# Moving the sums of weight quarters from GpSimd to VectorE, with a new PSUM bank for Ax and two small start-up steps placed later

**Profiler page.** One profiled execution on the slowest core, in us unless ns is written; L12 is line 12 of the kernel. 1 busy time (PEld: TensorE's weight loads), 2 busy tenths in 40 slices (PEclk: granted clock), 3 DMA queues, 4 the chain that ended last, 5 costly groups with the idle time before them and its releaser, 6 DMA issues.

```text
span 1756.3 us, 22046 instructions
## 1 busy us (share of the span) xinstructions
PE 1729.2 (98%) x8710; PEld 1481.6 (84%) x8710; DVE 1001.0 (57%) x1215; ACT 667.1 (38%) x841; POOL 117.1 (7%) x102
## 2 busy tenths in 40 slices
PE   8989999999999999999999999999999999999998
PEld 7978887888788889999999888888888888888887
DVE  7567776752544478776775543454545544464443
ACT  6656665662322267555552211232223211121110
POOL 0053444200000000000000000000000000000000
PEclk9799999999999999999999999999999999999999
DMA  8788787643665657766675665567767798887664
GB/s 236 215 282 291 268 290 267 209 135 102 228 241 198 226 188 286 273 234 239 246 257 188 242 237 203 209 206 253 232 210 234 267 334 306 302 319 266 235 242 159
DMA packets 184591, 419.61 MB, mean 239 GB/s; under 512 B 58980, under 2 KB 94660, under 8 KB 179848
## 3 DMA queue, kind: packets, MB, share of 16 engines
q1 hardware_dynamic: 174408, 381.35, 63.9%
q0 software_dynamic: 9216, 33.56, 5.2%
q10 hardware_dynamic: 864, 3.29, 0.6%
HBM read 272.11 MB, written 146.03 MB: 238 GB/s over the span
## 4 chain that ended last, share of the span: by engine, by line
PE 94%; DVE 4%; issue 1%; DMA 1%; ACT 0%; SPq 0%; DVEq 0%; ACTq 0%
PE acc L1309 68%; PE cps L1221 16%; PE cps L1257 4%; PE acc L1241 3%; DVE x_q L899 2%; PE acc L1288 1%; PE cps L1270 1%; PE cps L1265 0%; DVE x_lo L906 0%; PE cps L1288 0%; DMA gate_sb<-in_L_ffn_gate 0%; DVE g L912 0%; DMA st<-in_L_ffn_kernel 0%; ACT x_q L680 0%; DVE a_parts L967 0%
## 5 line engine op out<-in xcount | busy, mean ns | idle before, releaser
L1309 PE MATMUL acc<-w_hi,y_t 128*128 128x512 f32 x3584 | 995.7, 392 | 0.0
L1309 PEld LDWEIGHTS acc<-w_hi,y_t 128*128 128x128 f32 x3584 | 666.8, 188 | 134.9 <-issue 1.6
L1309 PE MATMUL acc<-w_lo,y_t 128*128 128x512 f32 x1792 | 554.1, 390 | 0.0
L1309 PEld LDWEIGHTS acc<-w_lo,y_t 128*128 128x128 f32 x1792 | 337.4, 188 | 71.7
L680 ACT COPY x_q<-x_raw 32x512 f32<-32x512 f32 x248 | 267.9, 1080 | 19.2 <-DVE x_lo L906 12.1
L1221 PE MATMUL cps<-cw_hi,x_hi 128*128 128x384 f32 (+2 forms) x768 | 231.3, 301 | 2.5 <-DVE x_lo L1056 2.0
L1000 DVE TENSOR_TENSOR g<-acc,g 128x1024 f32<-128x1024 f32 x96 | 117.2, 1222 | 201.8 <-PE acc L1241 116.3
L1221 PE MATMUL cps<-cw_lo,x_hi 128*128 128x384 f32 (+2 forms) x768 | 231.1, 301 | 0.0
L1221 PE MATMUL cps<-cw_hi,x_lo 128*128 128x384 f32 (+2 forms) x768 | 230.3, 300 | 0.0
L709 ACT CAST y_t<-g 128x1024 fp32r<-128x1024 f32 x96 | 101.2, 1054 | 336.5 <-PE acc L1309 302.0
L899 DVE COPY x_q<-x_raw 32x512 f32<-32x512 f32 x248 | 184.0, 742 | 6.7 <-DMA x_raw<-in_x 2.8
(11 more groups left out here) (104 smaller groups left out, 995.4 us busy)
## 6 DMA issues: line engine op xcount, KB each, us to landing
g<-A SPq DMA_DIRECT2D x80, 512.0 KB, 4.8
g<-U SPq DMA_DIRECT2D x80, 512.0 KB, 6.3
A<-g SPq DMA_DIRECT2D x64, 512.0 KB, 4.8
g<-in_x SPq DMA_DIRECT2D x64, 512.0 KB, 6.3
out<-g SPq DMA_DIRECT2D x64, 512.0 KB, 3.4
x_raw<-in_x SPq DMA_DIRECT2D x31, 1024.0 KB, 5.3
U<-g SPq DMA_DIRECT2D x48, 512.0 KB, 3.5
g<-in_L_ffn_kernel POOLq DMA_DIRECT2D x32, 512.0 KB, 8.2
```

The source lines that it names most:

```text
L1309: ins = T.matmul(acc[:, b, m, :], y_buf[b][:, c, part, :], wt[:, k % SLOTS, m * 512:(m + 1) * 512], start=(c == 0 and part == 0 and wt is ...
```

**Timings so far.**

| what | us |
|---|---|
| measured time, median of 3 runs (lowest to highest) | 1753.19 (1752.99 to 1755.68) |
| time of the profiled execution | 1758.09 |
| its span | 1756.3 |
| TensorE (PE) busy | 1729.2 (98%) |
| VectorE (DVE) busy | 1001.0 (57%) |
| ScalarE (ACT) busy | 667.1 (38%) |
| GpSimd (POOL) busy | 117.1 (7%) |

**Task.**

```
def reference(x, cond, conv_bias, conv_w, c_weight, gate, W, ffn_bias,
              lora_A, lora_B, lora_As, lora_Bs):
    # x (32, 128, 2048); conv_w (128, 32, 9), 4 groups; W (2048, 2048); 8 gates over 16 LoRAs of rank 32
    y = conv1d(x, conv_w, groups=4, pad=4) + (cond @ c_weight.T)[:, :, None] + conv_bias[None, :, None]
    base = y @ W + ffn_bias
    A_eff = einsum('bn,nri->bri', gate, lora_A)
    B_eff = einsum('bn,nor->bor', gate, lora_B)
    yb = y.reshape(8, 512, 2048)
    delta = einsum('bor,btr->bto', B_eff, einsum('bri,bti->btr', A_eff, yb))
    delta += einsum('or,btr->bto', lora_Bs, einsum('ri,bti->btr', lora_As, yb))
    return x + base + delta.reshape(base.shape)
```

**Change tried.** VectorE now computes the four combined quarters (the new function `form`), in halves that stand at the end of turns 1 to 13: a whole set in each of turns 1 to 3, half a set in each turn after. GpSimd only issues their loads and stores. Ax moves from bank 3 to bank 2 of `cps`, which is that of the first group convolved, and its wait is for that group's evacuation; the shared lora_B takes bank 3. At the start, the gate's copy on VectorE stands after the copies for the context product, the gate's TensorE instruction behind the first convolved group, and the 16 transposes of the shared lora_A behind the second.

```diff
--- before.py
+++ after.py
@@ -43,6 +43,7 @@
 AX_PHASES = (0, 1, 3, 4)
 EARLY_SPLIT = {5: 0, 8: 1, 11: 2}
 STAGE_AT = {2: (0,), 3: (1,), 4: (2, 3), 6: (4,), 9: (5,), 12: (6,)}
+FORM_AT = {u: ((u - 1, 0), (u - 1, 1)) for u in range(1, 4)} | {u: ((u // 2 + 1, u % 2),) for u in range(4, 14)}
 
 
 TAPS_OF = [(2, 1, 1, 0, 12, 0), (5, 0, 2, 0, 4, 12), (3, 2, 1, 0, 12, 4), (1, 0, 1, 4, 12, 0), (4, 3, 1, 0, 8, 8),
@@ -125,7 +126,7 @@
         a11_buf = [g[:, 2 + b] for b in range(2)]
         s1_buf = g[:, 4]
         s2_buf = b_raw[:]
-        ax_ps = cps[:, 3, 0:2 * P]
+        ax_ps = cps[:, 2, 0:2 * P]
         ax_words = ax_hl[:].bitcast(F32)
         axd_words = axd_hl[:].bitcast(F32)
         cw_strip = [w[:].rearrange("p g d m -> p g (d m)") for w in (cw_hi, cw_lo)]
@@ -646,18 +647,9 @@
                     pool.wait_ge(form_out, 64 * j)
                 for i, quarter in enumerate((B11, B12, B21, B22)):
                     V.dma_start(g[:, 2 + i], quarter[j]).then_inc(form_in, 16)
-                pool.wait_ge(form_in, 64 * (j + 1))
-                V.tensor_tensor(g[:, 5], g[:, 5], g[:, 3], ALU.subtract).then_inc(form_done, 1)
-                V.tensor_tensor(g[:, 3], g[:, 3], g[:, 2], ALU.subtract).then_inc(form_done, 1)
-                pool.wait_ge(form_done, 4 * j + 2)
-                V.dma_start(T7_d[j], g[:, 5]).then_inc(form_out, 16)
-                V.tensor_tensor(g[:, 2], g[:, 5], g[:, 2], ALU.add).then_inc(form_done, 1)
-                V.dma_start(T5_d[j], g[:, 3]).then_inc(form_out, 16)
-                pool.wait_ge(form_done, 4 * j + 3)
-                V.dma_start(T6_d[j], g[:, 2]).then_inc(form_out, 16)
-                V.tensor_tensor(g[:, 4], g[:, 4], g[:, 2], ALU.subtract).then_inc(form_done, 1)
-                pool.wait_ge(form_done, 4 * j + 4)
-                V.dma_start(T4_d[j], g[:, 4]).then_inc(form_out, 16)
+                for i, (buf, dst) in enumerate(((5, T7_d), (3, T5_d), (2, T6_d), (4, T4_d))):
+                    pool.wait_ge(form_done, 4 * j + i + 1)
+                    V.dma_start(dst[j], g[:, buf]).then_inc(form_out, 16)
 
         @block.scalar
         def _(act):
@@ -855,7 +847,7 @@
                     copy_turn(u)
                 if u == NP - 1:
                     act.wait_ge(bs_done, 1)
-                    A.copy(Bs_out, cps[:, 2, :]).then_inc(bs_copied, 1)
+                    A.copy(Bs_out, cps[:, 3, :]).then_inc(bs_copied, 1)
                 if u in (NP - 1, 5 * NP):
                     bias_hi(0 if u == NP - 1 else 1)
                 if f in (1, 4):
@@ -953,6 +945,18 @@
                 dve.wait_ge(other_in[b], 16 * (diff_index(u) // 2 + 1))
                 V.tensor_tensor(y_in_buf[b], y_in_buf[b], other[b], ALU.subtract).then_inc(diff_ready, 1)
 
+            def form(j, half):
+
+                if half == 0:
+                    dve.wait_ge(form_in, 64 * (j + 1))
+                    V.tensor_tensor(g[:, 5], g[:, 5], g[:, 3], ALU.subtract).then_inc(form_done, 1)
+                    V.tensor_tensor(g[:, 3], g[:, 3], g[:, 2], ALU.subtract).then_inc(form_done, 1)
+                else:
+                    dve.wait_ge(form_done, 4 * j + 2)
+                    V.tensor_tensor(g[:, 2], g[:, 5], g[:, 2], ALU.add).then_inc(form_done, 1)
+                    dve.wait_ge(form_done, 4 * j + 3)
+                    V.tensor_tensor(g[:, 4], g[:, 4], g[:, 2], ALU.subtract).then_inc(form_done, 1)
+
             def y_lo(u):
                 f, b = u // NP, u % 2
                 src = g[:, 0] if f == 0 else s2_buf if f == 2 else y_in_buf[b]
@@ -1034,9 +1038,6 @@
             V.tensor_copy(wpad[:, 3:3 + TAPS, :], wraw).then_inc(wpad_ready, 1)
             dve.wait_ge(id_ready, 2)
             V.tensor_reduce(rep[:], ident[:].rearrange("p (a r) -> p r a", r=R8), AX_X, ALU.add).then_inc(rep_ready, 1)
-            dve.wait_ge(small_in, 16 * 4)
-            V.tensor_copy(gate_exp.rearrange("b (n r) -> b n r", r=R8),
-                          gate_sb[:].unsqueeze(2).to_broadcast([NB, NL, R8])).then_inc(gexp_ready, 1)
             for d in range(3):
                 dve.wait_ge(cw_hi_ready, d + 1)
                 V.tensor_tensor(cw_lo[:, :, 2 - d].rearrange("p g (s o) -> p s g o", s=S4),
@@ -1076,18 +1077,20 @@
             dve.wait_ge(ctxt_done, 1)
             V.tensor_copy(cwT, acc[:, 0, 0, 0:CH]).then_inc(ctxt_ready, 1)
             V.tensor_copy(condT, acc[:, 0, 0, CH:CH + NS]).then_inc(ctxt_ready, 1)
+            V.tensor_copy(gate_exp.rearrange("b (n r) -> b n r", r=R8),
+                          gate_sb[:].unsqueeze(2).to_broadcast([NB, NL, R8])).then_inc(gexp_ready, 1)
+            rearrange_0(2, (0, 1, 2))
+            split_0(1)
+            dve.wait_ge(ctx_done, 1)
+            V.tensor_tensor(ctx_sum, acc[0:NS, 1, 0, 0:CH], bias_bc, ALU.add).then_inc(ctx_ready, 1)
+            rearrange_0(3, (0, 1))
+            split_0(2)
             dve.wait_ge(gcol_done, 1)
             V.tensor_copy(gate_col[:], acc[:, 0, 1, 0:NB]).then_inc(gcol_ready, 1)
             dve.wait_ge(gcol_ready, 1)
             dve.wait_ge(rep_ready, 1)
             V.tensor_tensor(G[:], gate_col[:].unsqueeze(2).to_broadcast([P, NB, R8]),
                             rep[:].unsqueeze(1).to_broadcast([P, NB, R8]), ALU.mult).then_inc(g_ready, 1)
-            rearrange_0(2, (0, 1, 2))
-            split_0(1)
-            rearrange_0(3, (0, 1))
-            split_0(2)
-            dve.wait_ge(ctx_done, 1)
-            V.tensor_tensor(ctx_sum, acc[0:NS, 1, 0, 0:CH], bias_bc, ALU.add).then_inc(ctx_ready, 1)
             split_0(3)
             dve.wait_ge(as_done, 1)
             V.tensor_copy(as_sb[:].rearrange("p h k r -> p (h k r)"), acc[:, 1, 1, :]).then_inc(as_copied, 1)
@@ -1175,6 +1178,8 @@
                     sum_ax(u)
                 if u < NP:
                     copy_mixed_B(u)
+                for j, half in FORM_AT.get(u, ()):
+                    form(j, half)
                 if u in (NP - 1, 5 * NP):
                     bias_lo(0 if u == NP - 1 else 1)
                 if f + 1 < 7 and p in EARLY_SPLIT:
@@ -1209,11 +1214,11 @@
                             pe.wait_ge(amix_dve, 2)
                         if i == 1 and v >= 2:
                             pe.wait_ge(bt_ready, v - 1)
-                        if i == 2 and v >= 3:
+                        if i == 0 and v >= 3:
                             pe.wait_ge(ax_ready, v - 1)
                         if i == 3 and v >= 2:
                             pe.wait_ge(bmix_copied, v - 1)
-                    elif v in (NP, NP + 1) and i == 2:
+                    elif v in (NP, NP + 1) and i == 0:
                         pe.wait_ge(ax_ready, NP + v - 1)
                     n = 0
                     for _, row, col, k0, k1, t0 in TAPS_OF:
@@ -1226,6 +1231,15 @@
 
                         pe.wait_ge(ctxt_ready, 2)
                         T.matmul(acc[0:NS, 1, 0, 0:CH], condT, cwT, start=True, stop=True).then_inc(ctx_done, 1)
+                        pe.wait_ge(gexp_ready, 1)
+                        T.matmul(acc[:, 0, 1, 0:NB], gate_exp, ident[0:NB, 0:NB], start=True, stop=True
+                                 ).then_inc(gcol_done, 1)
+                    if v == 0 and i == 1:
+                        pe.wait_ge(as_raw_in, 16)
+                        for t in range(WIN):
+                            ins = T.transpose(acc[:, 1, 1, t * RANK:(t + 1) * RANK], As_raw[:, t:L:WIN],
+                                              ident[0:RANK, 0:RANK])
+                        ins.then_inc(as_done, 1)
 
             def lora(u):
                 n, b = lora_index(u), u % 2
@@ -1250,9 +1264,9 @@
                 if u < NP:
 
 
-                    pe.wait_ge(y_evac, min(4 * max(u + 1, 2) + 3, 4 * NP))
+                    pe.wait_ge(y_evac, min(4 * max(u + 1, 2) + 1, 4 * NP))
                 elif u == 2 * NP - 1:
-                    pe.wait_ge(y_evac, 4 * NP + 3)
+                    pe.wait_ge(y_evac, 4 * NP + 1)
                 for c in range(NCH):
                     ins = T.matmul(ax_ps, a_parts[:, c, :], y_buf[b][:, c].rearrange("p h r -> p (h r)"),
                                    start=(c == 0), stop=(c == NCH - 1))
@@ -1325,7 +1339,7 @@
                     if c == 5 and u == NP - 1:
                         pe.wait_ge(bs_raw_in, 16)
                         for k4 in range(4):
-                            ins = T.transpose(cps[:, 2, k4 * P:(k4 + 1) * P], Bs_raw[:, k4 * P:(k4 + 1) * P], ident[:])
+                            ins = T.transpose(cps[:, 3, k4 * P:(k4 + 1) * P], Bs_raw[:, k4 * P:(k4 + 1) * P], ident[:])
                         ins.then_inc(bs_done, 1)
 
             pe.wait_ge(id_ready, 2)
@@ -1339,12 +1353,6 @@
             pe.wait_ge(small_in, 16 * 4)
             T.transpose(acc[:, 0, 0, 0:CH], cw_raw, ident[:])
             T.transpose(acc[:, 0, 0, CH:CH + NS], cond_raw, ident[0:NS, 0:NS]).then_inc(ctxt_done, 1)
-            pe.wait_ge(gexp_ready, 1)
```

(5 more changed lines are left out.)

**After the run.** Change in run time: -0.23%.

The kernel with the change takes 1750.13 us (median of 14 runs, 1747.42 to 1752.72); the kernel before took 1753.16 us beside it (14 runs, 1751.30 to 1759.22). The ratio is 0.9977, with a 95% interval of 0.9968 to 0.9986: about 4 us faster (0.0023 x 1753; the two medians differ by 3.0 us), a third of the 12 us that were forecast. The profiled execution took 1750.7 us, with a span of 1748.9. The profiled execution of before, at 1758.09 us, was 5 us above its own median, so the spans differ by more (7.4 us) than the kernels do.

What follows compares the result with a forecast made beforehand. TensorE, busy 1729 of 1756 us, was taken as the bound; 4.6 + 7.8 + 3 + 0.5 - 4 = 12 us less, 1753.2 - 12 = 1741 us, range 1732 to 1753.

Steps and rivals of the forecast that it cites:

- GpSimd slows VectorE: First phase: VectorE is late because GpSimd computes beside it; two x_lo subtractions took 7.39 us with it, 2.39 us without.
- Waits for x_lo with a_parts and for evacuations: First phase: 4.6 us gained without GpSimd's arithmetic; 7.8 us of TensorE waiting before Ax nearly all removed, also by Ax's bank.
- The clock: First phase: three stretches of 44 us at granted clock 0.96 lose 5 us of work; 3 us counted as recovered.
- VectorE standing for quarters: Turns two to four: VectorE waits up to some 7 us for sets taking 20 to 27 us; 4 us charged.
- The start: Start-up: VectorE freed from the gate's copy, about 2 us, against 17 small TensorE instructions between groups; 0.5 us gained.

**Why the direction was right and the size wrong.**

**The main cause of the outcome.** The sums on VectorE bring all that was forecast for them, and the two other parts give most of it back. Forecast were 4.6 us for the low part of x and a_parts, 7.8 for the evacuations, 3 for the clock, less 4 for the wait for quarters: 11.4 us. With the sums alone moved, the kernel ran at 0.9930 of the kernel before (0.9911 to 0.9950), 12.3 us faster. That this meets the 11.4 is in part luck: the terms were read from an execution 5 us above its median, and of the 4 us charged at most 1.9 were lost. With Ax moved to the first group's bank as well, it ran at 0.9950 (0.9932 to 0.9968), 3.5 us of that lost, with overlapping intervals. With the start-up steps moved too, which is the whole change, it ran at 0.9977, another 4.7 us lost, which leaves 4 us. By the medians, each against the kernel before beside it, the three are 10.7, 6.5 and 3.0 us faster. The other order says the same: with Ax's bank alone put back the whole change ran at 0.9963 (2.5 us better), and the moved start-up steps alone made the kernel before slower, 1.0017 (1.0001 to 1.0033).

**GpSimd slows VectorE: right.** The prediction read from two x_lo subtractions, 7.39 us beside GpSimd's arithmetic and 2.39 us without, that VectorE is held up by it. Over 250 us of the first phase the copies of x fell from 1049 to 595 ns and the x_lo subtractions from 1722 to 1236 ns. The Trainium skill, page "SBUF — State Buffer", section "SBUF: two separate sides", tells of a port pair that VectorE and GpSimd lock against each other for a whole instruction, VectorE in operations of a two-port mode or with two SBUF inputs. The trace agrees for the copies and for x_lo, and for the evacuation from PSUM, which took 0.69 us also where a sum of GpSimd ran beside it. It agrees most plainly for the last sum of Ax, which has two SBUF inputs: 0.29 us alone, 2.16 and 2.10 us the two times that a sum of GpSimd, of 2.4 us, ran beside it. The y_lo subtraction, which also has two SBUF inputs, took 1217 ns before and 1219 ns after, and says nothing of this, since no sum of GpSimd ran beside any of its 16 in these turns. Once it was GpSimd that took longer: at 278.85 us a sum took 3.60 us instead of 2.4, beside a subtraction of VectorE that kept its 1.21 us.

**Waits for x_lo with a_parts and for evacuations, 4.6 and 7.8 us: right, but partly credited to the wrong part.** TensorE's longest wait for a_parts of 4.9 us shrank to 1.0, and the evacuation waits of 7.8 us to 0.3. The prediction gave Ax's new bank a share in the second. With the sums alone moved and Ax in its old bank, those waits were already down to 1.5 us: a VectorE that is not slowed evacuates nearly in time.

**The clock, 3 us: right in kind, its size open.** TensorE stood idle from 96 to 100 us before and was granted 0.57 in the next 4 us; after, it was idle for 0.2 us in these 8 us and was granted 1.00. The stretches from 264 to 352 us, at 0.96 before, are at 1.00 after. The execution in the profile of before lay 5 us above the median, however (1758.09 us against 1753.16). With only the start-up steps moved, and GpSimd computing as before, these two stretches were at 1.00 as well, and turns 1 to 15 (from VectorE's first to its last copy of mixed B, of which it makes one at the end of each turn from 0 to 15) took 354.6 us and not 361.0, in a run that lay 3.5 us below its median. So part of what the profile of before showed is not lost in every run; with the sums moved the same turns took 344.6 to 346.7 us in six traces.

**VectorE standing for quarters, 4 us lost: right in kind, too large.** VectorE stood 3.2, 4.1 and 5.2 us in turns 2 to 4. Turns 3 and 4 took 23.69 and 24.90 us where 23.34 is the undisturbed length, so TensorE lost at most 1.9 us there (1.1 to 3.0 us in the five other kernels with the sums moved).

**The start, 0.5 us gained: wrong, the largest miss.** The step said that the 2 us by which VectorE is free earlier outweigh 17 small TensorE instructions (the gate's and the 16 transposes of the shared lora_A) between the groups of the first convolution. The first copy of mixed B, at the end of turn 0, came at 82.6, 84.1 and 86.8 us in three traces with the moved start and at 80.8, 80.8 and 81.9 us in three with the old one, 3.3 us later on average (84.5 against 81.2); three pairs of kernels that differ by it say 3.0, 4.7 and 5.8 us (1.0017 against 1; 0.9977 against 0.9950; 0.9963 against 0.9930, the last pair with the sums on VectorE and the old bank of Ax), and 3.4, 3.4 and 4.6 us by the medians. So the step measured some 3 to 6 us lost where 0.5 us gained was forecast. Three things stand behind it. First, VectorE's head start depends on when the gate's data land: 8.44 us in the profile of before, but 7.1 and 7.3 us in two later runs with the old start, whose convolutions began at 12.9 and 13.1 us and not at 14.3. Against the 12.1 us of the moved start that is worth 1 us, not 2. Second, the 16 transposes take 1.88 us on the chain, and cost nothing in the idle time where they ran before. With the transposes alone put back into the whole change, the kernel was at 0.9964 (0.9977 with them moved) and its first copy at 81.0 us. Third, TensorE's clock: in the same three traces with the moved start the last two groups, behind the transposes, took 5.02 us once and 6.57 us twice, the latter with the granted clock at 0.50 for part of the time (1.2 GHz, its lower level), and in one of them the second group took 4.37 us instead of 2.6. Whether the moved steps bring this on is not shown. The Trainium skill, page "TensorE: Matmul & The Clock Gate", section "What's actually happening", describes half rate as the default that activity releases; the traces agree in that the first group of every run is slow (4.2 to 4.7 us for 18 matmuls, 2.6 us later). That the idle time ahead lengthens the slow part is not shown: with the transposes done a second time in that idle time (0.9963) the later groups took no less than in a kernel that left it idle.

**The price of Ax's new bank: missing from the prediction.** The sum has the bank only on the side of the gains. The first group convolved now waits until the last Ax in its bank has been summed, where the third group waited before and had two groups' time in hand. In the first phase this costs nothing. At the beginning of the second convolved phase VectorE computes x_lo and evacuates a product (2.39 and 1.22 us) before it sums Ax, and TensorE waits 2.6 us. All four traces with the new bank show that wait, and none with the old one. From the last copy of mixed B (the end of turn 15) to the end the kernel needed 1316.5 to 1318.6 us with it and 1314.5 to 1315.0 us without. The 1318.6 us are of a run in which the granted clock was 0.50 from 624 to 627 us, right behind that wait; the other three with the wait, and the four without it, stayed at 1.00 there. So the wait may cost some 2 us more in part of the runs; in how many was not measured. The bank gives 1.1 us back in the first phase, so the other traces explain about 0.4 us; the ratios of two pairs say 2.5 and 3.5 us, with intervals that overlap, and the medians 3.0 and 4.2 us. That the bank brings nothing on the whole is shown; how much it costs stays open between 0.4 and some 4 us.

**What to carry to other kernels.**

When VectorE is late, look first at what GpSimd computes beside it: some 81 us of GpSimd's sums (117.1 less 35.8 us busy) held VectorE up so much that VectorE was busy 18 us less once it did them itself. A small instruction that runs in an engine's idle time is free where it stands, and moving it behind the work that ends the idle time puts its full length on the chain. When a tile changes banks, follow the waits of both neighbours into every phase, also into the one turn where the order of the other engine is different. One profile of a kernel whose runs spread by 8 us is one draw: before a wait is counted as gained, see how far that execution lies above the median. Of three edits made together, run each alone: here one of them was worth more than all three.

**What the runs showed of the hardware that was not expected.**

The granted clock and the speed of TensorE do not agree at the start. From 14 to 18 us of the kernel before the granted clock reads 1.00, yet weight loads take 0.33 us, as they do at 0.50, and fall to 0.19 us only after 18.3 us (start, us, instruction):

```profile
18.05 0.33 PEld L1221 LDWEIGHTS cps<-cw_hi,x_hi 128*128 128x128 f32 x1
18.26 0.28 PE L1221 MATMUL cps<-cw_hi,x_hi 128*128 128x128 f32 x1
18.26 0.25 PEld L1221 LDWEIGHTS cps<-cw_lo,x_hi 128*128 128x128 f32 x1
...
19.14 0.19 PEld L1221 LDWEIGHTS cps<-cw_lo,x_hi 128*128 128x128 f32 x1
```

In three of the eight traces the clock does read 0.50 from 12 to 16 us, and the first group takes as long (4.4 to 4.7 us) as in the five where it reads 1.00 (4.2 to 4.7). So at the start the length of a weight load is the better witness.

The clock also falls while TensorE is busy with no wait of over 0.1 us: up to 90 us it was granted 0.50 in several stretches, of 3.5 to 14 us in the kernel before and up to 17 us after, at times that differ from run to run. The mixing of lora_A does not feel it: its 32 matmuls with strided weights take 7.00 us at 26.55 us, at a mean granted clock of 0.89, and 7.17 us at 71.65 us, at 0.50. The convolution does: two groups take 5.02 us at 1.00 and 6.57 us with part of them at 0.50. So slow stretches are cheap over the mixing and dear over the convolution, and what a start costs depends on where they happen to fall.
